# Weighted slot results scattered by node, respread weight loads, and an earlier first slot in a graph kernel

### What is the reference?

```python
def _L1_gnn_ref(x, gate_W, gate_b, Wl, bl, Wr, edge_index):
    ...
    gates = jax.nn.softmax(x @ gate_W + gate_b, axis=-1)
    top_v, top_i = jax.lax.top_k(gates, TOP_K)
    ...
    def sage_conv(h, W_l, b_l, W_r):
        aggr = jax.ops.segment_sum(h[src], dst, num_segments=n) * inv_deg
        return aggr @ W_l + b_l + h @ W_r
    expert_outs = []
    for e in range(NUM_EXPERTS):
        h = x
        for l in range(LAYERS):
            h = sage_conv(h, Wl[e, l], bl[e, l], Wr[e, l])
            h = jax.nn.relu(h)
        expert_outs.append(h)
    expert_outputs = jnp.stack(expert_outs, axis=1)
    sel = jnp.take_along_axis(expert_outputs, top_i[:, :, None], axis=1)
    return jnp.sum(sel * top_v[:, :, None], axis=1)
...
x = _layernorm(x + _L0_gnn_ref(...), axis=-1)
x = _layernorm(x + _L1_gnn_ref(...), axis=-1)
x = _layernorm(x + _L2_gnn_ref(...), axis=-1)
x = _layernorm(x + _L3_gnn_ref(...), axis=-1)
```

### What was edited?

A slot's table entry becomes a record of four words: the row to gather, the node's place in the result, the gate value, and one unused. ReLU takes the gate value as its scale. GpSimd scatters each slot's rows by node, three slots after it issued their gathers, and SyncE loads the rows back in node order, with two plain additions on VectorE. ScalarE normalises, by a scale and a shift that GpSimd makes. Loads 2 to 4 of the slot matrices stand between the stores of aggregated rows; load 7 stands behind the biases. Slot 0 is transposed and split in the last aggregation, and the slots' transposes of aggregated rows use two other banks. Declarations, semaphores and renamed waits are left out below.

```diff
+        slot_records = keep("slot_records", [P, SLOTS, 4], I32)
+        shift_of_rows = keep("shift_of_rows", [P, 2, 2])
         slot_place = keep("slot_place", [1, 2, SLOTS + 1], I32)
         one_plus_eps = keep("one_plus_eps", [P, 2])
...
-        no_rows = at(ROUTE + 3552, "no_rows", [P, SLOTS], I32)
+        slot_of = at(ROUTE + 3552, "slot_of", [P, 2, NT], I32)
+        records = at(ROUTE, "records", [P, 2, NT, 4], I32)
...
         agg_rows = nc.dram_tensor("agg_rows", [NE * NP, D], F32)
+        slot_outputs = nc.dram_tensor("slot_outputs", [2 * NP + P * SLOTS, D], F32)
...
-                    for q in range(5):
-                        load_routed(q)
+                    load_routed(0)
+                    load_routed(1)
                 for n in range(NT):
                     store_agg(e * NT + n)
+                    if n in (0, 1, 2) and e + 1 == NE:
+                        load_routed(n + 2)
                     if n == 1 and e + 1 < NE:
                         load_first(e + 1, 1)
...
             sp.wait_ge(aggregated, A_EX + NE * NT)
-            for q in range(5, 2 * NE):
-                load_routed(q)
+            load_routed(5)
+            load_routed(6)
             for i in (0, 1):
                 sp.wait_ge(agg_stored[i], 16 * NE * NT // 2)
             for e in range(NE):
                 sp.dma_start(bias1_second[:, e],
                              b1[e, 1].partition_broadcast(P)).then_inc(expert_bias_first_loaded, 16)
 
-            slot_out_rows = slot_outputs.rearrange("(p s) f -> p s f", p=P)
-            for s_ in range(SLOTS):
-                sp.wait_ge(slot_out_ready, s_ + 1)
-                sp.dma_start(slot_out_rows[:, s_, :], slot_out[:]).then_inc(slot_out_stored, 16)
-            for n in range(0, NT, 2):
+            load_routed(7)
+
+            def reload_x1(n):
                 need(sp, x1_reloaded[n // 2 % 2], 16 * (n // 4))
                 sp.dma_start(x_nodes[:, n:n + 2, :], x1_spill[:, n:n + 2, :]).then_inc(x1_reloaded[n // 2 % 2], 16)
+
+            back = slot_outputs[0:2 * NP, :].rearrange("(j n p) f -> n p j f", j=2, n=NT)
+            sp.wait_ge(second_linear_done, SLOTS)
+            reload_x1(0)
+            sp.wait_ge(slot_out_stored, 16 * SLOTS)
+            for n in range(NT):
+                need(sp, rows_back_loaded[n % 2], 16 * (n // 2))
+                need(sp, gated_added, 2 * (n - 3))
+                sp.dma_start(rows_back[:, n % 4], back[n]).then_inc(rows_back_loaded[n % 2], 16)
+                if n % 2 == 0 and n + 2 < NT:
+                    reload_x1(n + 2)
             sp.wait_ge(slot_out_stored, 16 * SLOTS)
             sp.dma_start(w2_raw[:, :, 1], w2).then_inc(w2_loaded, 16)
...
                 for j in (0, 1):
                     g.indirect_dma_start(slot_table[:, :], bass.IndirectOffsetOnAxis(ap=slot_of[:, j, n:n + 1], axis=0),
-                                         row_of[:, j, n:n + 1], None).then_inc(slot_table_written, 16)
             g.wait_ge(slot_rows_loaded, 16)
             g.wait_ge(first_linear_done, R_EX + NE * NT)
...
+            def slot_scatter(s_):
+                g.wait_ge(slot_out_ready, s_ + 1)
+                g.indirect_dma_start(slot_outputs[:, :], bass.IndirectOffsetOnAxis(ap=slot_records[:, s_, 1:2], axis=0),
+                                     slot_out[:], None).then_inc(slot_out_stored, 16)
+
             for s_ in range(SLOTS):
                 upto = min(s_, NE - 1) + 1
                 need(g, hidden_rows_transposed, s_)
                 g.indirect_dma_start(slot_gathered[:, 0], None, h_rows[:, :],
-                                     bass.IndirectOffsetOnAxis(ap=slot_rows[:, s_:s_ + 1], axis=0)).then_inc(slot_gathered_h[s_ % 2], 16)
+                                     bass.IndirectOffsetOnAxis(ap=slot_records[:, s_, 0:1], axis=0)).then_inc(slot_gathered_h, 16)
                 for i in (0, 1):
                     g.wait_ge(agg_stored[i], 16 * upto * NT // 2)
                 need(g, slot_agg_transposed, s_)
                 g.indirect_dma_start(slot_gathered[:, 1], None, agg_rows[0:upto * NP, :],
-                                     bass.IndirectOffsetOnAxis(ap=slot_rows[:, s_:s_ + 1], axis=0)).then_inc(slot_gathered_agg[s_ % 2], 16)
-
-            def gather_back(n):
-                need(g, gated_added, 2 * (n - 3))
-                for j in (0, 1):
-                    g.indirect_dma_start(rows_back[:, n % 4, j], None, slot_outputs[:, :],
-                                         bass.IndirectOffsetOnAxis(ap=slot_of[:, j, n:n + 1], axis=0)).then_inc(
-                                             rows_gathered[2 * (n % 4) + j], 16)
-
-            g.wait_ge(slot_out_stored, 16 * SLOTS)
-            for n in range(3):
-                gather_back(n)
+                                     bass.IndirectOffsetOnAxis(ap=slot_records[:, s_, 0:1], axis=0)).then_inc(slot_gathered_agg, 16)
+                if s_ >= 3:
+                    slot_scatter(s_ - 3)
+            for s_ in range(SLOTS - 3, SLOTS):
+                slot_scatter(s_)
+
+            def shift(n, b, since):
+                need(g, norm_rstd, n + 1, since)
+                g.tensor_tensor(shift_of_rows[:, b, 1:2], shift_of_rows[:, b, 0:1], rstd_of_rows[:, b, 1:2], ALU.mult).then_inc(norm_shift, 1)
+
             for n in range(NT):
                 rstd(n, n % 2, N_L1)
-                if n + 3 < NT:
-                    gather_back(n + 3)
+                shift(n, n % 2, N_L1)
 
 
 
...
+            def slot_hi(s_):
+                a.wait_ge(hidden_rows_transposed, s_ + 1)
+                need(a, slot_h_used, s_)
+                nc.scalar.activation(slot_split[:, 0, 0], psum_bank[s_ % 2], ACT.Relu).then_inc(hidden_hi, 1)
+                a.wait_ge(slot_agg_transposed, s_ + 1)
+                need(a, second_linear_done, s_)
+                nc.scalar.copy(slot_split[:, 1, 0], psum_bank[6 + s_ % 2]).then_inc(slot_agg_hi, 1)
+
...
                     if e + 1 == NE and 1 <= n <= 5:
                         routed_hi(n - 1)
-
+                    if e + 1 == NE and n == 6:
+                        slot_hi(0)
+
 
             def slot_relu(s_):
                 a.wait_ge(slot_biased, s_ + 1)
-                nc.scalar.activation(slot_out[:], slot_out[:], ACT.Relu).then_inc(slot_out_ready, 1)
-
-            for s_ in range(SLOTS):
+                nc.scalar.activation(slot_out[:], slot_out[:], ACT.Relu, scale=record_gate[:, s_, 2:3]).then_inc(slot_out_ready, 1)
+
+            a.wait_ge(slot_rows_loaded, 16)
+            record_gate = slot_records[:].bitcast(F32)
+            for s_ in range(1, SLOTS):
                 slot_hi(s_)
-                if s_ < 3:
-                    routed_hi(5 + s_)
-                if s_ >= 1:
-                    slot_relu(s_ - 1)
+                if s_ < 4:
+                    routed_hi(4 + s_)
+                slot_relu(s_ - 1)
             slot_relu(SLOTS - 1)
+
+            def x2_norm(n):
+                b = n % 2
+                a.wait_ge(norm_shift, n + 1)
+                nc.scalar.activation(x_nodes[:, n, :], gated_rows[:, b], ACT.Identity, bias=shift_of_rows[:, b, 1:2],
+                                     scale=rstd_of_rows[:, b, 1:2]).then_inc(layer_output_ready, 1)
 
             def x2_hi(n):
                 a.wait_ge(layer_output_ready, N_L1 + n + 1)
                 nc.scalar.copy(g2[:, 0, n], x_nodes[:, n, :]).then_inc(features_hi, 1)
 
             for n in range(NT):
+                x2_norm(n)
                 x2_hi(n)
                 if n in (3, 6):
...
                     v.wait_ge(route_chain, at_ + 4)
                     nc.vector.tensor_tensor(product[:], mask[:, j], first_row[:].unsqueeze(1).to_broadcast(wide), ALU.mult).then_inc(route_chain, 1)
...
-                    nc.vector.tensor_tensor(sums[:, 1, j], sums[:, 1, j], node_f32[:], ALU.add).then_inc(route_chain, 1)
+                    nc.vector.tensor_tensor(records[:, j, :, 0], sums[:, 1], node_f32[:], ALU.add)
+                    nc.vector.tensor_scalar(records[:, j, :, 1], node_f32[:], float(j * NP), None, ALU.add)
+                    nc.vector.memset(records[:, j, :, 3], 0).then_inc(route_chain, 1)
                     at_ += 7
                 v.wait_ge(route_chain, at_)
-                nc.vector.tensor_copy(slot_of[:], sums[:, 0])
...
+            def slot_lo(s_):
+                v.wait_ge(hidden_hi, s_ + 1)
+                nc.vector.scalar_tensor_tensor(slot_split[:, 0, 1], psum_bank[s_ % 2], 0.0, slot_split[:, 0, 0].bitcast(F32), ALU.max,
+                                               ALU.subtract).then_inc(hidden_split, 1)
+                v.wait_ge(slot_agg_hi, s_ + 1)
+                nc.vector.tensor_tensor(slot_split[:, 1, 1], psum_bank[6 + s_ % 2], slot_split[:, 1, 0].bitcast(F32),
+                                        ALU.subtract).then_inc(slot_agg_split, 1)
 
...
                 else:
                     for q in range(5):
                         routed_lo(q)
```

(132 more changed lines are left out.)

19 lines of the change are left out of this document (3 added, 16 removed).

### What did one profiled run look like?

The page is one execution under the profiler, slowest core; times in us unless marked ns, Lnnn a source line. Parts: engine busy times, 40 slices in busy tenths (PEclk is TensorE's granted clock), DMA queues, the critical chain, the costliest instruction groups (busy, mean ns, idle before and its releaser), DMA issues.

```text
span 1509.9 us, 18546 instructions
## 1 busy us (share of the span) xinstructions
PE 1372.5 (91%) x6325; PEld 1080.5 (72%) x6325; DVE 856.1 (57%) x1462; ACT 494.2 (33%) x839; POOL 417.1 (28%) x527
## 2 busy tenths in 40 slices
PE   6889999999999999879994997499999979999994
PEld 4658787888888888668883686366666657878883
DVE  7766524414514223333334758688989856996554
ACT  7870313222222222332221311045555433322220
POOL 1001000000130000023233413588888833432111
PEclk9999899999999999989997999799999999999997
DMA  3010101122221212454446201378777751100111
GB/s 114 1 71 29 70 29 64 56 84 77 91 84 50 91 49 101 151 188 129 124 124 235 93 22 56 126 246 256 248 246 249 231 173 35 43 21 23 48 49 35
DMA packets 61599, 159.02 MB, mean 105 GB/s; under 512 B 9616, under 2 KB 10128, under 8 KB 58832
## 3 DMA queue, kind: packets, MB, share of 16 engines
q1 hardware_dynamic: 43040, 99.47, 18.8%
q0 software_dynamic: 18480, 58.48, 12.8%
HBM read 120.41 MB, written 37.51 MB: 105 GB/s over the span
## 4 chain that ended last, share of the span: by engine, by line
PE 67%; DVE 10%; POOL 8%; DMA 8%; issue 4%; ACT 2%; SPq 0%; POOLq 0%; DVEq 0%; ACTq 0%
PE banks L2048 11%; PE banks L2024 10%; PE banks L2026 10%; PE banks L2025 10%; PE banks L2012 3%; PE banks L1976 3%; POOL gathered_more L828 3%; POOL gathered L828 3%; PE banks L2088 3%; PE banks L2089 3%; PE banks L2090 3%; DMA gathered<-x_table,src_index 2%; POOL edge_attr_split L819 2%; DMA gathered_more<-x_table,src_index 1%; PE banks L1887 1%
## 5 line engine op out<-in xcount | busy, mean ns | idle before, releaser
L2048 PE MATMUL banks<-h_split,adj_src_dst 128*128 128x512 f32 x800 | 184.6, 393 | 6.2 <-ACT agg_nodes L1017 6.2
L2048 PEld LDWEIGHTS banks<-h_split,adj_src_dst 128*128 128x128 f32 x800 | 151.9, 190 | 38.3 <-ACT agg_nodes L1017 6.7
L2024 PE MATMUL banks<-w_first,x_agg_split 128*128 128x512 f32 x400 | 156.9, 392 | 2.7 <-DVE x_agg_split L1627 1.7
L2025 PE MATMUL banks<-w_first,x_agg_split 128*128 128x512 f32 x400 | 155.8, 390 | 0.0
L2026 PE MATMUL banks<-w_first,x_agg_split 128*128 128x512 f32 x400 | 155.8, 389 | 0.0
L2024 PE MATMUL banks<-w_hi,split 128*128 128x512 f32 x320 | 132.4, 414 | 11.0 <-DVE split L1761 5.9
L2026 PE MATMUL banks<-w_hi,split 128*128 128x512 f32 x320 | 128.1, 400 | 0.0
L2025 PE MATMUL banks<-w_lo,split 128*128 128x512 f32 x320 | 127.9, 400 | 0.0
L1429 DVE TENSOR_TENSOR h_nodes<-banks,bias_first 128x512 f32<-128x512 f32 x40 | 27.7, 691 | 133.6 <-PE banks L2026 133.6
L776 POOL DMA_INDIRECT slot_gathered<-h_rows,slot_rows x23 | 23.1, 1003 | 277.5 <-PE banks L2070 141.4
L2191 PE MATMUL banks<-w_edge_split,edge_attr_split 128*128 128x512 f32 x157 | 80.5, 513 | 20.2 <-POOL edge_attr_split L819 20.1
(11 more groups left out here) (285 smaller groups left out, 3025.2 us busy)
## 6 DMA issues: line engine op xcount, KB each, us to landing
h_rows<-h_nodes SPq DMA_DIRECT2D x40, 256.0 KB, 2.0
agg_rows<-agg_nodes SPq DMA_DIRECT2D x40, 256.0 KB, 2.0
edge_attr_raw<-in_edge_attr_dram SPq DMA_DIRECT2D x40, 256.0 KB, 2.7
w_stage<-in_w_dram SPq DMA_DIRECT2D x9, 1024.0 KB, 5.0
w_routed_raw<-in_w_dram SPq DMA_DIRECT2D x8, 1024.0 KB, 7.0
w_raw<-in_w_dram SPq DMA_DIRECT2D x32, 256.0 KB, 3.8
slot_outputs<-slot_out SPq DMA_DIRECT2D x23, 256.0 KB, 3.6
x_for_residual<-x_spill SPq DMA_DIRECT2D x20, 256.0 KB, 2.6
```

What stands on the lines that cost most here:

```text
L2024: nc.tensor.matmul(out, xh[:, c], wh[:, k, :], start=start and k == 0, stop=False)
L2025: nc.tensor.matmul(out, xh[:, c], wl[:, k, :], start=False, stop=False)
L2048: last = nc.tensor.matmul(psum_bank[2 + m % 2], adj_src_dst[:, k, n * P:(n + 1) * P], h_split[:, half, k], start=k == 0 and half == 0, sto ...
```

### How fast was the old version?

| | before |
|---|---|
| time, median of 3 runs | 1509.45 us (1503.99 to 1513.76) |
| profiled execution: its time, its span | 1511.84 us, 1509.9 us |
| TensorE matmul busy | 1372.5 us (91%) |
| VectorE busy | 856.1 us (57%) |
| ScalarE busy | 494.2 us (33%) |
| GpSimd busy | 417.1 us (28%) |
| last expert's aggregation, 593 to 648 us: TensorE busy, granted clock | 48.75 of 55 us, 0.94 |
| slots, 648 to 806 us: TensorE busy, granted clock | 149.41 of 158 us, 0.97 |
| weighing and normalising, 806 to 826 us: TensorE busy, granted clock | 0.01 of 20 us, 0.62 |
| then with the first L2 aggregations, 826 to 853 us: TensorE busy, granted clock | 23.36 of 27 us, 0.90 |

### What was expected?

The prediction took TensorE to hold the path except at three seams and the slot stage between them. Terms of -9, -5 and -6 us, with +5 allowed against them, sum to -15: 1494 us, range 1480 to 1508.

### Did it help?

The edit hardly moved the run time (-0.35%).

The changed kernel takes 1503.94 us (median of 12 runs, 1501.16 to 1506.87); the kernel before, run beside it, 1509.24 us (median of 12). The ratio is 0.9965, with a 95% interval from 0.9952 to 0.9978: 5.3 us faster, clear of the noise but within 1%, where 15 us were forecast.

The account below looks back on a forecast made before the run.

Parts of the forecast that it names:

- first seam: Last aggregation: with the loads spread, TensorE's 6.2 us idling and the slower matmuls behind it go; -9 us.
- second seam: Aggregation's end to first slot product: 11.3 us and some 2 us of slow matmuls go, two 4 us return; net -5.
- the loop of the single slot buffer: Among the slots: bias, ReLU, then indirect scatter from one buffer, against a slot period of 6.4 us; +5 us allowed.
- two stalls of 4 us: First slots: slot 2's gather beside weight loads, and product 3 waiting for the late-split last weight matrix; about 4 us each.
- third seam: TensorE's 20.1 us wait for node results: direct reload, VectorE without normalisation, tiles every 3.3 us for 3.9; -6 us.
- The way to slower that the prediction named: Slots: the single-buffer loop binds at 7.7 us a slot, costing 29 us; about 1518 us; slower by over 1%: 0.09.

### Why was the prediction right and wrong?

The measured gain is 5.3 us, from 1509.24 to 1503.94 us, where 15 were forecast. The main cause of the gain is that the loads of slot matrices stand between the stores of aggregated rows; with these loads put back in one block the kernel took 1512.16 us, against 1510.14 for the kernel before in the same set of runs. The main cause of what is missing is that a 2 MB transfer of third-layer weights was pushed behind the reload of the result rows in SyncE's list, while ScalarE's in-order list still had the cast of these weights ahead of tile 4's normalisation; with the casts alone moved behind tiles 7 and 8 the kernel took 1491.52 us. The time lies inside the stated range of 1480 to 1508 us, but it got there with one step wrong and two errors that nearly cancelled by luck.

- **The first seam, last aggregation: forecast -9, measured -8.0.** Right in mechanism and size. It held that stores of aggregated rows queued behind five weight loads and so stalled TensorE. The first store is now issued at 602.04 us, behind two loads, where it was issued at 609.10 behind five of 1 MB; TensorE's wait of 6.2 us went, and so did the slower clock behind it (granted 0.91 from 617.87 to 647.56 us before, 1.00 in the whole aggregation now): 200 matmuls at 0.227 us each, where the 120 behind the wait had taken 0.249 each.
- **The second seam, start of the slots: forecast -5, and the loop of the single slot buffer at +5. Measured -1.1 for both.** The step let the wait ahead of the first slot product go, and with it that product's slow matmuls, and let two stalls of 4 us return. The first part came: from the transposes behind the aggregation to the first product it is 0.8 us where it was 11.2, and that product takes 2.4 us less. The stalls came too: 3.2 us for slot 2's gather and 4.3 us for the last slot matrix. Left out, and so put at nothing, was the clock behind each of the two. The timeline of the changed kernel shows it for slot 3:

```profile
667.56 0.60 PE L2082 MATMUL banks<-ident,slot_gathered 128*128 128x128 f32 x4
672.42 0.79 PE L2109 MATMUL banks<-w_routed,slot_split 128*128 x1 [4.26 <-DVE w_routed L1468]
673.01 0.63 PE L2110 MATMUL banks<-w_routed,slot_split 128*128 x1
673.43 0.63 PE L2111 MATMUL banks<-w_routed,slot_split 128*128 x1
...
680.07 0.39 PE L2110 MATMUL banks<-w_routed,slot_split 128*128 x1
680.30 0.39 PE L2111 MATMUL banks<-w_routed,slot_split 128*128 x1
680.53 0.60 PE L2077 MATMUL banks<-ident,slot_gathered 128*128 128x128 f32 x4
```

  The product ran from 672.42 to 680.53, 8.1 us, where an undisturbed one takes 5.5 (24 matmuls at 0.228), and slot 1's, behind the other stall, ran from 653.63 to 660.79: together 2.6 + 1.7 = 4.3 us. A matmul behind such a stall starts 0.43 us after the last one and not 0.23. The granted clock was 0.50 from 672.42 to 677.70, TensorE's lower level of 1.2 GHz, and 0.97 from there to 680.53. So -10.4 and -2.4 came, 3.2, 4.3 and 4.3 went against them, and the sum of these, -1.0, is near the -1.1 measured. The Trainium skill, "TensorE: Matmul & The Clock Gate", section "HAM oscillation — how this bites in real kernels", tells of the same cycle, in which a wait for data lets the clock fall and the next group of matmuls starts at half rate; these rows agree.

- **The loop of bias, ReLU and scatter around the single slot buffer did not bind among the slots.** 5 us were allowed for it, with scatters landing like the indirect gathers by which the kernel before loads its result rows back, in 5.5 us. The last scatter took 2.7 us from issue to landing (802.59, in the chain of the changed kernel), so bias, ReLU and scatter come to about 4.5 us, against 6.33 us for a slot. VectorE's bias, in the timeline of the changed kernel, kept the period of before (802.03 - 795.71 = 6.3 us there):

```profile
783.55 0.69 DVE L1596 TENSOR_TENSOR slot_out<-banks,bias_second 128x512 f32<-128x512 f32 x1
...
789.89 0.69 DVE L1596 TENSOR_TENSOR slot_out<-banks,bias_second 128x512 f32<-128x512 f32 x1
...
796.22 0.69 DVE L1596 TENSOR_TENSOR slot_out<-banks,bias_second 128x512 f32<-128x512 f32 x1
```

  Only twice did a bias wait for a scatter: 0.4 us at one slot, and at the last slot, whose bias began 1.13 us behind the start of the last matmul where it was 0.54 before (799.74 to 800.87, and 805.55 to 806.09). That is 0.6 us, within the third seam. The 5.5 us belonged to 20 gathers issued close together beside other transfers, and were no measure of one scatter among few; the slots' own gathers landed in 3.3 and 3.5 us (medians, 655 to 801 us). The Trainium skill, "DMA: Bandwidth & Descriptors", section "Anatomy of one DMA — SWDGE (gpsimd) path", fits a transfer from GpSimd as 2.0 us and its bytes over 436 GB/s: an estimate of 2.6 us for this scatter's 256 KB, and the measured 2.7 us agrees. The way to slower that the prediction named, a loop of 7.7 us a slot, falls with the 2.7 us.

- **The third seam, from the last slot to the third layer, where TensorE waits for node results: forecast -6, measured +3.0. This step failed.** It priced the scatter, the reload and VectorE's shorter list, and those came: the first wait fell from 20.1 to 15.8 us. It did not ask what stood behind the reload in SyncE's list and who waits for that in order. SyncE issues a tile's reload only when a row buffer is free, so the weights' transfer, which before the change had left 12.1 us behind the last slot matmul, left 27.7 us behind the last slot matmul, at 827.39, and landed at 835.38; ScalarE stood still for 11.3 us at the cast, and TensorE behind it for 9.9. The numbers of the step itself were good: with the casts out of the way, behind tiles 7 and 8, the seam took 49.3 us against 55.8 before, -6.5 where -6 was forecast, and its tiles came every 3.3 us as forecast. With the transfer moved up among the rows instead, the casts in their old places, the kernel took 1493.64 us.

So by the stretches the sum missed by 9 us (-6.1 against -15), and that one step missed by 9; the errors in the second seam and in the loop, +3.9 and -5, nearly cancelled.

### What carries over to other kernels?

When a change inserts waits into an engine's list, read on past the inserted lines: whatever stands behind them moves too, and its consumers keep their place in their own lists. Before pricing a stretch by its busiest engine, list for each engine the instructions in it that belong to a later stage (weights, constants) and look up when what they need will land. Price a stall on TensorE with the matmuls behind it, which started at half rate here: 4.3 us of stall cost 6.9.

### What did the runs show that was not expected?

Moving the transfer up among the rows delayed row tiles (tile 3's normalisation began at 825.46, and at 822.60 in the changed kernel, with the last slot matmul at 799.78 and 799.74) and yet cost the seam only 1.2 us against moving the casts (50.5 and 49.3 us). The 36 matmuls ahead of that tile began behind a wait of 15.95 us and took 11.00 us, 0.31 each, so TensorE came to it late as well; that this is why the delay hardly counts is argued from these rows and was not tried by itself.

The split of the last slot matrix, put ahead by one slot, traded a wait of 4.3 us for one of 2.6: two splits now stand one behind the other in VectorE's list, from 661.57 for 4.50 us, and slot 3's rows wait behind them.
